# A fused attention and expert-layer kernel: the load of a later job's input is issued ahead of the operand loads on SyncE's queue

**Profiler page.** One profiled execution on the slowest core, in us unless ns is written; L12 is line 12 of the kernel. 1 busy time (PEld: TensorE's weight loads), 2 busy tenths in 40 slices (PEclk: granted clock), 3 DMA queues, 4 the chain that ended last, 5 costly groups with the idle time before them and its releaser, 6 DMA issues.

```text
span 798.7 us, 20931 instructions
## 1 busy us (share of the span) xinstructions
PE 625.3 (78%) x6008; PEld 357.5 (45%) x6009; DVE 485.1 (61%) x1428; ACT 414.9 (52%) x974; POOL 436.9 (55%) x926
## 2 busy tenths in 40 slices
PE   2799999998997796667786668776768888279993
PEld 1455555555554443323333233333334444179993
DVE  1354777677774456666755656654657773547773
ACT  2124666566664344456544455454556667056773
POOL 6034666666665555525445556445556557437774
PEclk9999999999997677798868898878788899589998
DMA  4645686345442333233224334234333310233320
GB/s 109 122 105 103 161 190 132 82 100 112 111 99 63 82 81 81 55 81 74 58 59 88 68 68 85 64 69 87 57 76 81 81 44 22 100 92 90 91 83 13
DMA packets 76620, 68.31 MB, mean 86 GB/s; under 512 B 10724, under 2 KB 67703, under 8 KB 76544
## 3 DMA queue, kind: packets, MB, share of 16 engines
q1 hardware_dynamic: 67632, 55.76, 33.0%
q10 hardware_dynamic: 5952, 4.73, 2.5%
q0 software_dynamic: 2960, 6.91, 2.5%
HBM read 44.34 MB, written 22.69 MB: 84 GB/s over the span
## 4 chain that ended last, share of the span: by engine, by line
PE 57%; DMA 13%; DVE 8%; issue 7%; SPq 5%; ACT 5%; POOL 4%; ACTq 0%; DVEq 0%; POOLq 0%
PE ps_max L496 12%; DMA xin<-x_dram 11%; PE ps_acc L565 11%; PE ps_max L503 5%; DVE negmax L961 5%; PE ps_mv L586 4%; PE ps_x L613 4%; SPq L403 3%; PE ps_max L758 3%; PE ps_acc L637 3%; PE ps_acc L770 3%; PE ps_exp L534 2%; PE ps_acc L623 2%; PE ps_acc L630 2%; PE ps_exp L758 2%
## 5 line engine op out<-in xcount | busy, mean ns | idle before, releaser
L961 DVE TENSOR_REDUCE negmax<-ps_max 128x2 f32<-128x512 f32 (+1 forms) x448 | 303.2, 684 | 158.3 <-PE ps_max L503 83.2
L796 ACT ACTIVATE probs<-ps_exp 128x512 f32<-128x512 f32 x448 | 259.2, 595 | 180.3 <-PE ps_exp L534 173.9
L496 PE MATMUL ps_max<-qk_ops 48*128 48x256 bf16 (+1 forms) x1024 | 190.1, 287 | 122.7 <-DVE negmax L961 91.1
L534 PE MATMUL ps_exp<-qk_ops 51*128 51x256 bf16 (+1 forms) x1024 | 180.7, 282 | 2.1 <-ACT probs L796 1.7
L496 PEld LDWEIGHTS ps_max<-qk_ops 48*128 48x128 bf16 x1024 | 65.9, 99 | 217.4 <-issue 105.2
L565 PE MATMUL ps_acc<-probs,v_aug 128*32 128x256 f32 (+1 forms) x2048 | 141.3, 399 | 0.8 <-POOL probs L1313 0.6
L1313 POOL TENSOR_SCALAR_AFFINE_SELECT probs<-probs 128x256 f32<-128x256 f32 (+1 forms) x192 | 90.6, 483 | 92.4 <-ACT probs L796 91.4
L565 PEld LDWEIGHTS ps_acc<-probs,v_aug 128*32 128x32 f32 x2048 | 57.5, 118 | 63.1 <-issue 35.0
L503 PE MATMUL ps_max<-causal_g,shifted_b 64*128 64x256 bf16 (+2 forms) x384 | 85.0, 306 | 0.0
L534 PEld LDWEIGHTS ps_exp<-qk_ops 51*128 51x128 bf16 x1024 | 64.8, 98 | 7.0 <-ACT probs L796 5.4
L1403 POOL DMA_INDIRECT rows_dram<-rows,slot_u x32 | 33.1, 1036 | 57.5 <-DVE slot_u L1144 51.9
(11 more groups left out here) (143 smaller groups left out, 998.8 us busy)
## 6 DMA issues: line engine op xcount, KB each, us to landing
parts_dram<-parts SPq DMA_DIRECT2D x32, 384.0 KB, 3.0
qk_ops<-parts_dram SPq DMA_DIRECT2D x64, 192.0 KB
qk_ops<-parts_dram SPq DMA_DIRECT2D x64, 128.0 KB
trow<-rows_dram SPq DMA_DIRECT2D x39, 130.0 KB, 2.1
qk_ops<-parts_dram SPq DMA_DIRECT2D x64, 64.0 KB
xin<-in_L_attn_x_dram SPq DMA_DIRECT2D x16, 128.0 KB, 5.9
xres<-in_L_attn_x_dram SPq DMA_DIRECT2D x16, 128.0 KB, 2.4
w_all<-in_L_ffn_w_dram ACTq DMA_DIRECT2D x8, 256.0 KB, 3.8
```

Source lines behind the costliest of these rows:

```text
L496: last = nc.tensor.matmul(bank[:, a * nk:(a + 1) * nk], q_ops[at:at + PAIR_ROWS, r, h, blk * P:(blk + 1) * P], k_ops[at:at + PAIR_ROWS, r, ...
L534: last = nc.tensor.matmul(bank[:, w * nq:(w + 1) * nq], k_ops[at:end, r, h, kb * P:(kb + 1) * P], q_ops[at:end, r, h, q0:S], start=(w == 0 ...
L796: nc.scalar.activation(probs[:, hf, u], ps_exp[u % 2][:], ACT.Exp, scale=SCALE).then_inc(exp_done, 1)
L961: nc.vector.tensor_reduce(dst, src, AX.X, ALU.max, negate=True).then_inc(max_reduced, 1)
```

**Timings so far.**

| what | value |
|---|---|
| time, median of 3 runs | 803.84 us |
| the profiled execution's own time | 800.51 us |
| its span in the profile | 798.7 us |
| PE (TensorE matmul) busy | 625.3 us, 78% |
| DVE (VectorE) busy | 485.1 us, 61% |
| ACT (ScalarE) busy | 414.9 us, 52% |
| POOL (GpSimd) busy | 436.9 us, 55% |
| granted TensorE clock, mean | 0.88 |
| share of the chain of waits: PE; DMA; DVE | 57%; 13%; 8% |
| of it `xin<-x_dram`, a transfer | 11% |

**Task.**

```python
x = L0_attn_x
x = _layernorm(x + attn(x), axis=-1)                 # layer 0: causal
# layer 1
hn = _layernorm(x, ln1_g, ln1_b)
q, k, v = hn @ wq + bq, hn @ wk + bk, hn @ wv + bv   # 16 heads of 8
x2 = x + softmax(q k^T / sqrt(8)) v @ wo + bo
hn2 = _layernorm(x2, ln2_g, ln2_b)
idx = jnp.argmax(hn2 @ gate_w + gate_b, axis=-1)
mid = relu(hn2 @ w1[idx] + b1[idx])
x = _layernorm(x + x2 + mid @ w2[idx] + b2[idx])
```

**Patch.** In SyncE's list of a slot, `load_input` of job n+4 moves from behind the six loads of `qk_ops` (and the store of layer 0's output) to the head of the list. What each transfer waits for, and its size, stay.

```diff
             def slot(i, par, n):
+                if is_job(n + 4) and n > -3:
+                    load_input(i, par, n, 4)
                 if is_job(n + 2):
                     load_ops(i, par, n, 2, 0)
                     load_ops(i, par, n, 2, 1)
                 if is_job(n - 2) and layer_of(n - 2) == 0:
                     store_x1(i, par, n)
-                if is_job(n + 4) and n > -3:
-                    load_input(i, par, n, 4)
                 if is_job(n + 1):
                     load_max(i, par, n, 1, 0)
```

**After the run.** Change in run time: -8.9%.

The time fell from 803.84 us to 731.84 us (median of 3 runs, 731.54 to 735.91). The ratio is 0.9106, with a 95% interval of 0.9033 to 0.9179. The profiled executions differ by 68.9 us in span, 798.7 to 729.8.

A forecast was written before the change was run, and what follows sets the result against it. Layer 1 slots were taken as bound by a loop through the input transfer, on which VectorE waits. From 803.84 us, a middle gain of 62 us (bounds 54 and 69.6) gave 741 us, between 729 and 756.

The forecast's parts named there:

- The input load goes out 3.15 us sooner and loses the operands ahead of it: SyncE's layer 1 input load: earlier issue plus no operand bytes ahead, up to 7.5 us sooner, removing VectorE's 5.49 us wait.
- The operands can wait half a slot: SyncE's operand loads go out 0.4 us later, but are wanted only half a slot on.
- The way to be slower: Operands, delayed 0.4 us in each of 28 slots, become TensorE's wait: 803.84 plus 11, 815 us; slower by over 1%: 0.01.
- Layer 0 gives nothing: In layer 0 the waits for the input are small, so moving its load brings no gain.
- The lower bound of the gain: Layer 1 slots: 23.8 us with the wait against 20.2 without, 3.6 us for each of 15 slots, 54 us.
- the middle: Whole-kernel gain taken between the 54 us lower bound and the 69.6 us of VectorE waits: 62 us.

**Why the prediction was right, and where it was too small.**

The prediction was 741 us, from 729 to 756, faster with a chance of 0.96. The measured time is 731.84 us, in the lower part of the range.

**The main cause.** In 15 of the 16 slots that read a layer 1 input, VectorE stood waiting for that transfer, 69.6 us in all before and none after. TensorE stood behind it: its matmuls for the score maxima waited 75.2 us for VectorE's reductions before and 21.1 after. The 15 slot lengths between the first and the last of these loads shrank by 66.6 us (350.5 to 283.9), and the spans differ by 68.9. With the layer 1 loads moved alone the kernel took 733.65 us, and with the load in the middle of the operand loads 747.12 (25.0 us of waits left). With the load one job ahead but behind the operand loads no wait was left, and the kernel took 725.82 and 735.72 us in its comparable executions (739.08 in the median of all five): the same gain by another way of having the input there in time.

**The input load goes out 3.15 us sooner and loses the operands ahead of it.** Both were said to count, up to 7.5 us together. That was right: the load landed some 9.8 us behind the head of SyncE's list before the change (3.15 and 6.6) and 2.1 after. The shares are now known in part. With six small transfers ahead, which delay the issue by 2.14 us but bring hardly any bytes, 0.9 us of waits came back in the whole kernel and the time was 731.53 us. What counted most were the bytes: the load took 6.6 us to land behind all six operand loads, 4.8 behind three of them and 2.1 behind none or behind six small ones. The Trainium skill ("DMA: Bandwidth & Descriptors", section "Queues, rings and completion order") states that each DMA engine consumes descriptors in ring order, and that a transfer's completion lands only after the earlier writes of that engine; the three landing times agree. The last 1.0 us of the late issue was not run. An estimate from the slot of before: with the whole 3.15 us and a landing in 2.1, the input would have come 5.25 us behind the head of the list, and VectorE had run out of work at 4.46 (its wait of 5.49 us ended at 9.95). That is a wait of 0.8 us, some 12 us in 15 slots, so the late issue is not free.

**The operands can wait half a slot.** Right, though the delay was 0.8 us and not the 0.4 of the prediction: the first of them starts 0.8 us behind the head of the list in the changed kernel and 2.8 us with the small transfers ahead, and in neither does TensorE wait for them in the steady slots. The way to be slower, 815 us with the operands as the new wait, did not come about. (It counted 28 slots with the load behind operand loads; there are 30, so 816.)

**Layer 0 gives nothing.** Right: the first layer 1 input load starts at 240.0 us before and 239.7 after, and the kernel that moves only layer 1's loads has the whole gain.

**The size: the step that failed.** The lower bound of the gain took one slot without an input load, 20.2 us against 23.8 with the wait, as what every slot would become: 3.6 us for each of 15, 54 us. I then went to the middle, 62 us, and it was 66.6 in those slots. The slot that I took was one with TensorE's clock at the lower level in part of it (a mean of 0.83), which the prediction left out of account. After the change such slots do take 20.1 us, and at the full clock they take 17.9. The four matmuls of the v projection, 1.22 us at the lower level and 0.71 at the full one, show seven of the sixteen slots at the full clock after and one before. A rough account, worked out from these: 15 slots times 3.6 us is 54, and 6 more slots at the full clock times 2.2 us (20.1 less 17.9) is 13, together 67 against 66.6 measured. The term left out was the clock's, some 13 us. TensorE's busy time in these slots says the same size: 258.4 us before and 244.0 after, 14.4 less for the same matmuls.

That the account comes out to 0.4 us is chance, as the slots are not alike. The first three of the 15, which still score jobs of layer 0, became 19.0 us shorter (65.7 to 46.7, or 6.3 each) at a mean granted clock of 0.74 before and 1.00 after. The other twelve became 47.6 us shorter, 4.0 each. So 3.6 us a slot was near the mark for the twelve and far too small for the three.

That the sum of the waits, 69.6 us, comes so near to the gain is then partly chance. At the lower clock a slot lost a wait of 4.6 us and became only 3.6 us shorter, since about 1 us comes back as other waits. VectorE's waits for TensorE's score matmuls are 54.0 us in 47 before and 69.8 in 85 after, in the stretches with these slots (240 to 600 us, and 240 to 560):

```profile
DVE negmax L961 <- PE ps_max L496: 54.0, 47, 2.4
```

```profile
DVE negmax L961 <- PE ps_max L496: 69.8, 85, 2.4
```

**Why more slots are at the full clock is not settled.** The obvious reason, that TensorE no longer stands idle in the wait, is not shown. Two runs put matmuls into the wait of the kernel before. With 36 a slot the clock had fallen before they began in the one slot that was read, 12 of 16 slots stayed low and the time was 850.51 us. With 14, TensorE still stood 2.3 us of the wait in one slot, 16 of 16 stayed low and the time was 808.19. Neither run gets to the seven full slots of the changed kernel while the wait stays, and as neither filled the wait as meant, neither rules the reason out. In the changed kernel the level still fell in nine slots, though its maxima never waited longer than 1.2 us for VectorE in these slots (4.8 before), so a stand as long as the old wait is not needed for a fall. That the clock's share goes with the change is measured; its mechanism is not.

**What to carry to other kernels.**

Look at what stands ahead of a transfer on its queue in bytes, not only in issues: 128 KB landed 2.1 us after issue alone and 6.6 us behind 768 KB, and here most of the wait in a slot came of that difference. Put the transfer with the nearest deadline first; here the operands, wanted half a slot later, bore 2.8 us without loss. When one slot of a trace is taken as the model of what all will become, check its granted clock first, as a slot with the same work took 20.1 us at a mean clock of 0.83 and 17.9 at 1.00.

**What the runs showed of the hardware.**

- The landing time of a 128 KB load grows with the bytes issued ahead of it on the same queue: 2.1 us with none just ahead, 4.8 behind 384 KB, 6.6 behind 768 KB (medians of 16; in six of the sixteen loads behind 768 KB the 128 KB store of layer 0's output was ahead too). Six transfers of 64 bytes ahead leave it at 2.1.
- TensorE's granted clock was at the lower level at the v projection of 9 of 16 slots after the change, with no wait for the input left, and matmuls added to fill the wait ran at either level: 14 in 1.70 us in one slot, 33 in 7.2 us in another, where the level had fallen before they began.
- Profiled executions of kernels with no input wait, or 0.9 us of it in all, run longer at the lower mean granted clock, roughly: spans of 724.1 us at 0.921, 724.6 at 0.919, 729.8 at 0.900 and 731.5 at 0.902.
